# Layer-norm rows split in token layout and turned by DMA transposes, host layouts with long runs, and a new order, in a macaron block on eight cores

## The chip, the cores and the metric

One Trainium2 chip, eight NeuronCores. Each core runs the same program on its own sequence of 1,024 tokens, and nothing passes between the cores. The metric is the device time of the slowest core in microseconds (us), lower is better.

## What is computed

Per core, for x of 1024 x 256 (float32):

```
x = x + 0.5 * ffn(layernorm(x))
x = x + attention(layernorm(x))
x = x + 0.5 * ffn(layernorm(x))
ffn(y)       = (silu(y @ Wg.T) * (y @ Wu.T)) @ Wd.T          # 256 -> 768 -> 256, integer weights / 127
attention(y) : qkv = y @ Wqkv + b; q', k' = elu(q)+1, elu(k)+1; 16 heads of 16
               out = (causal sum of q'.k' v) / (q' . cumsum(k') + 1e-6) @ Wo + bo
layernorm(y) = (y - mean) / sqrt(var + 1e-5)
```

Float32 operands go to TensorE as two float16 halves: hi = float16(a), lo = float16(a - hi). A gate or up tile is four matmuls (two halves of the rows, two blocks of 128 of the contraction), a projection six.

## The kernel before, in words

The 1,024 tokens are two halves of 512. A half has four tiles of 128 tokens, which form two pairs. Three stages with two halves each give six layer norms, numbered 1 to 6: 1 and 2 before the first feed-forward, 3 and 4 before the attention, 5 and 6 before the second feed-forward. Odd numbers are the first half of the tokens.

A layer norm is made in token layout (128 tokens on the partitions): `ln_stats` (L712, VectorE) four statistics and six tiny operations, `pow_rstd` (L352, GpSimd) the power, `ln_apply` (L744, VectorE) the normed rows `xn`, float32. The matmuls want the features on the partitions. So `transpose_xn` (L1157, TensorE) turns each pair with four float32 transposes of 128 x 128 through the identity into a PSUM bank, `copy_xt` (L465, ScalarE) writes hi from that bank to `xT16`, and `lo_of_xt` (L755, VectorE) writes lo. `wait_xt` (L1151) is TensorE's wait for both ahead of the first matmul that reads them.

The feed-forward has 24 steps n (0 to 5, 6 to 11, 12 to 17, 18 to 23: one group of six per half and stage). A step is `gate_up(n, 0)` and `gate_up(n, 1)` (L1171) on TensorE into two PSUM banks, `silu_of` (L473, ScalarE), `gate_times_up` (L764, VectorE), then the hi half on ScalarE (`hi_of_h`, L480) and the lo half on GpSimd (`lo_of_h`, L376), and `down(n)` (L1198), eight matmuls. The gate of step n+1 waits for the silu of step n, the up of step n+1 for the product of step n.

The attention has, per half, `project_qk` (L1229) and `project_v` (L1250), elu and +1 in parts on ScalarE and VectorE, `transpose_k` (L1267), eight chunks of 128 tokens (n = 0 to 7) with `score` (L1280, two parts), `mask` (L832) and `values` (L1340), the sums of earlier chunks (`key_values` L1303, `copy_kv` L525, `states` L846, `past` L1322), and the denominators (`denominators` L1360, `reciprocals` L862, `repeat_rden` L548, `spread` L1376), `normalise` (L873) and `output` (L1386) with `attention_residual` (L887).

Every engine has one order written out by hand in its `program`: GpSimd L392, ScalarE L582, VectorE L990, TensorE L1404. Semaphores connect them; an instruction that waits holds back everything behind it on its engine. SyncE issues all DMAs: the loads of x, the weights and the biases at the start, and four stores of 256 KB at the end. Ahead of the stores it waits for a decision (`largest`, L948, six reductions over weights and one bias on VectorE, and `count_hits`) by which a second, unsplit program would follow; with these inputs it does not run.

Of the kernel before, what the change touches and what calls it, by code (L numbers as in the profile page):

```python
# [71 lines left out]
def build(nc, x, w_gate, w_up, w_down, w_qkv, b_cols, b_v, w_out, b_out, out):  # L72
    x_t = x.rearrange("(h t p) e -> h p t e", h=2, p=P)
    out_t = out.rearrange("(h t p) e -> h p t e", h=2, p=P)

    with ExitStack() as ctx:
# [14 lines left out]
        bqk = sb("bqk", [P, 4])  # L91
        minus_bqk = sb("minus_bqk", [P, 4])
        bqk_up = sb("bqk_up", [P, 4])
        bv = sb("bv", [P, E])
        bo = sb("bo", [P, E])
# [15 lines left out]
        ones = sb("ones", [P, HALF])  # L111
# [27 lines left out]
        xn = sb("xn", [P, T, E])  # L139
        xT = sb("xT", [P, 2, KE, HALF])  # L140
# [21 lines left out]
        no_state = sb("no_state", [P, GROUP])  # L162
# [45 lines left out]
        xt_lo_done = sem("xt_lo_done")  # L208
        gate_done = sem("gate_done")
# [59 lines left out]

        def decision(eng):  # L270

            eng.wait_ge(branch_ready, 1)
            return eng.value_load(use_split[0:1, 0:1], min_val=0, max_val=1)
# [20 lines left out]
        def _(sp):  # L294
            def load_gate_up(i):
                cols = PARTS[i]
                for j, (dst, src) in enumerate(((wg, w_gate), (wu, w_up))):
                    sp.dma_start(dst[:, :, cols].bitcast(I32),
                                 src[:, cols].rearrange("(k p) n -> p k n", p=P)).then_inc(gate_up_loaded[j][i], 16)

            def load_x(h):
                for i in range(2):
                    sp.dma_start(xin[:, h, 2 * i:2 * i + 2], x_t[h, :, 2 * i:2 * i + 2]).then_inc(x_loaded[h][i], 16)
# [4 lines left out]
            sp.dma_start(wd[:, :, :].bitcast(I32),  # L308
                         w_down.rearrange("(k p) n -> p k n", p=P)).then_inc(w_down_loaded, 16)
            load_x(1)  # L310
            sp.dma_start(bqk[:, :], b_cols).then_inc(biases_loaded, 16)
            sp.dma_start(bv[:, :], b_v.broadcast_to([P, E])).then_inc(biases_loaded, 16)
            sp.dma_start(bo[:, :], b_out.broadcast_to([P, E])).then_inc(biases_loaded, 16)
            for i, (dst, src) in enumerate(((wqkv, w_qkv), (wo, w_out))):
                sp.dma_start(dst[:, :, :], src.rearrange("(k p) n -> p k n", p=P)).then_inc(att_w_loaded[i], 16)

            def program(split, b):
                for h in range(2):
                    for i in range(2):

                        sp.wait_ge(res_done, b * N_DN + (4 + 2 * h + i + 1 + 2))
                        sp.dma_start(out_t[h, :, 2 * i:2 * i + 2], xr[:, h, 2 * i:2 * i + 2]).then_inc(x_stored[h], 16)
# [9 lines left out]

            within_limits = decision(sp)
# [6 lines left out]
        def _(pool):  # L340
# [6 lines left out]
            nc.gpsimd.memset(ones[:, :], 1.0)  # L347
# [44 lines left out]
            def program(split, b):  # L392
# [9 lines left out]
                lo_of_h(split, b, 5)  # L402
                lo_of_h(split, b, 6)
                lo_of_h(split, b, 7)
                pow_rstd(ln + 3)
                lo_of_h(split, b, 8)
                add_b_out(b, 0)
                lo_of_h(split, b, 9)
                lo_of_h(split, b, 10)
                lo_of_h(split, b, 11)  # L410
                second_heads(b, 0, 0)
                second_heads(b, 0, 1)
                pow_rstd(ln + 4)
                head_sums(b, 0, 0)
                head_sums(b, 0, 1)
                add_b_out(b, 1)
# [9 lines left out]
                lo_of_h(split, b, 12)  # L426
# [3 lines left out]
                lo_of_o(split, b, 7)  # L430
                lo_of_h(split, b, 13)
                lo_of_h(split, b, 14)
                pow_rstd(ln + 6)
                lo_of_h(split, b, 15)
                if split:
                    choice.append(decision(pool))
                lo_of_h(split, b, 16)
# [1183 lines left out]
```

## Time and profile before

| | |
|---|---|
| runs shown, us | 148.41, 149.2, 149.5 (median 149.2) |
| the profiled execution's own time, us | 148.04 |
| its span, slowest core, us | 146.0 (the others 143.9 to 145.0) |
| granted TensorE clock, mean of a core | 0.992 to 0.999 of full speed |
| TensorE matmul busy | 127.8 us (88%) |
| VectorE busy | 106.5 us (73%) |
| ScalarE busy | 69.0 us (47%) |
| GpSimd busy | 58.6 us (40%) |
| HBM read, written | 4.72 MB, 1.05 MB |

The busy shares are means over the whole span. The span is cut to instructions of one core; the time also has what lies around them. Between the last load (24 us) and the first store (131 us) the program moves no data by DMA.

### The profile page before, as it was taken

What the parts mean: (1) busy time and instruction counts of PE and PEld (TensorE: products, weight loads), DVE (VectorE), ACT (ScalarE), POOL (GpSimd) and SP (SyncE); (2) the same over time, 40 slices, a digit from 0 to 9 for tenths busy, and PEclk for the clock granted to TensorE, in tenths of its full rate; (3) what the DMA queues carried; (4) which work ended last, traced back from release to release, by engine and by line L of the source; (5) the groups of instructions that cost most, each with busy time, mean ns of one, the idle gap of its engine ahead of it and who ended that gap; (6) DMA issues with size and microseconds to landing.
All of it is one profiled execution on the core that took longest, in us unless ns stands there. A gap on an engine that the chain in (4) does not pass through costs nothing.

```text
span 146.0 us, 4564 instructions; the slowest of 8 cores (143.9 to 146.0 us)
## 1 busy us (share of the span) xinstructions
PE 127.8 (88%) x1947; PEld 81.1 (56%) x1947; DVE 106.5 (73%) x251; ACT 69.0 (47%) x123; POOL 58.6 (40%) x58
## 2 busy tenths in 40 slices
PE   6947799979979999789998979898979969999970
PEld 2334353646634487564766867695456527565660
DVE  7962698969887389996738977999986886344350
ACT  4065437633538992337479613651318314543510
POOL 8710365335657650236830690200128553063600
PEclk9999999999999999999999999999999999999998
DMA  4699880000000000000000000000000000004004
GB/s 141 157 291 250 184 257 16 4 0 0 0 0 4 2 0 0 0 4 4 7 4 4 4 0 4 4 4 4 0 4 0 4 2 0 4 0 146 0 7 150
DMA packets 5048, 6.11 MB, mean 42 GB/s; under 512 B 416, under 2 KB 4256, under 8 KB 5024
## 3 DMA queue, kind: packets, MB, share of 16 engines
q1 hardware_dynamic: 5024, 5.77, 14.2%
q8 instruction: 17, 0.28, 0.9%
q14 instruction: 7, 0.06, 0.2%
HBM read 4.72 MB, written 1.05 MB: 40 GB/s over the span
## 4 chain that ended last, share of the span: by engine, by line
PE 54%; DVE 14%; issue 11%; POOL 7%; DMA 4%; ACT 4%; SPq 1%; POOLq 0%; DVEq 0%; ACTq 0%
PE ps L1143 29%; PE ps L1223 10%; DMA wu<-w_up 4%; PE ps L1167 4%; PE ps L1298 3%; PE ps L1353 3%; PE ps L1335 3%; DVE stats L726 3%; POOL hT L374 2%; POOL oT L389 2%; DVE scores L841 2%; DVE xr L787 2%; POOL hT L381 2%; DVE h L771 1%; ACT silu L477 1%
## 5 line engine op out<-in xcount | busy, mean ns | idle before, releaser
L381 POOL TENSOR_TENSOR hT<-h,hT 128x512 f16<-128x512 f32 x22 | 26.2, 1193 | 43.3 <-ACT hT L485 43.3
L1143 PE MATMUL ps<-xT,wg 128*128 128x512 f16 (+1 forms) x100 | 24.8, 371 | 2.7 <-ACT xT L470 1.2
L771 DVE SCALAR_TENSOR_TENSOR h<-ps,silu 128x512 f32<-128x512 f32 x24 | 16.5, 688 | 14.1 <-PE ps L1143 5.8
L1143 PE MATMUL ps<-xT,wu 128*128 128x512 f16 (+1 forms) x100 | 24.9, 371 | 1.7 <-DVE h L771 1.6
L477 ACT ACTIVATE silu<-ps 128x512 f32<-128x512 f32 x24 | 14.3, 594 | 24.4 <-PE ps L1143 24.4
L1223 PE MATMUL ps<-wd,hT 128*128 128x256 f16 x192 | 23.6, 273 | 0.0
L1223 PEld LDWEIGHTS ps<-wd,hT 128*128 128x128 f16 x192 | 18.8, 98 | 5.3
L485 ACT ACTIVATE hT<-h 128x512 f16<-128x512 f32 x24 | 14.9, 625 | 14.2 <-DVE h L771 14.1
L1143 PEld LDWEIGHTS ps<-xT,wu 128*128 128x128 f16 x100 | 9.1, 98 | 12.4 <-DVE h L771 3.5
L1143 PEld LDWEIGHTS ps<-xT,wg 128*128 128x128 f16 x100 | 9.3, 98 | 11.7 <-ACT xT L470 1.5
L356 POOL TENSOR_TENSOR rstd<-var_eps,minus_half 128x4 f32<-128x4 f32 (+1 forms) x7 | 6.6, 938 | 15.4 <-DVE var_eps L741 15.4
L1298 PE MATMUL ps<-qz,hT 32*64 32x128 f32 x256 | 10.8, 280 | 1.1 <-DVE scores L841 0.6
L374 POOL TENSOR_TENSOR hT<-hT,kcum 128x512 f32<-128x512 f32 x4 | 6.8, 1709 | 12.0 <-DVE kcum L828 12.0
L1143 PE MATMUL ps<-xT,wqkv 128*128 128x512 f16 x48 | 11.0, 379 | 0.1
L841 DVE TENSOR_TENSOR scores<-ps,causal_sub 128x1024 f32<-128x1024 f32 x8 | 9.7, 1212 | 1.3 <-PE ps L1298 1.3
L1167 PE MATMUL ps<-ident,xn 128*128 128x128 f32 x48 | 7.3, 280 | 3.3 <-DVE xn L751 3.3
L1298 PEld LDWEIGHTS ps<-qz,hT 32*64 32x64 f32 x256 | 6.9, 131 | 4.2 <-issue 2.2
L760 DVE TENSOR_TENSOR xT<-ps,xT 128x512 f16<-128x512 f32 x12 | 7.6, 677 | 2.1 <-ACT xT L470 2.0
L470 ACT ACTIVATE xT<-ps 128x512 f16<-128x512 f32 x12 | 6.8, 592 | 4.9 <-PE ps L1167 4.9
L1167 PEld LDWEIGHTS ps<-ident,xn 128*128 128x128 f32 x48 | 5.2, 140 | 6.2 <-issue 5.2
L1353 PE MATMUL ps<-scores,v_tok 64*32 64x64 f32 x512 | 6.9, 224 | 1.4 <-issue 1.2
L751 DVE TENSOR_SCALAR xn<-xr,mean,rstd 128x256 f32<-128x256 f32 x16 | 7.3, 509 | 1.0 <-POOL rstd L356 1.0
(114 smaller groups left out, 194.0 us busy)
## 6 DMA issues: line engine op xcount, KB each, us to landing
xin<-x SPq DMA_DIRECT2D x4, 256.0 KB, 7.6
out<-xr SPq DMA_DIRECT2D x4, 256.0 KB, 2.5
wd<-w_down SPq DMA_DIRECT2D x1, 768.0 KB, 13.5
wqkv<-w_qkv SPq DMA_DIRECT2D x1, 768.0 KB, 10.2
wg<-w_gate SPq DMA_DIRECT2D x1, 512.0 KB, 8.7
wu<-w_up SPq DMA_DIRECT2D x1, 512.0 KB, 10.6
wg<-w_gate SPq DMA_DIRECT2D x1, 256.0 KB, 6.3
wu<-w_up SPq DMA_DIRECT2D x1, 256.0 KB, 6.5
```

Of the source, the lines that this page charges most:

```text
L374: nc.gpsimd.tensor_tensor(z[:, h, f, :], qT[:, h, f, :], kcum[:, h, f, :], ALU.mult).then_inc(z_done, 1)
L381: nc.gpsimd.tensor_tensor(hT16[:, s // KF, s % KF, 1, :], h32[:, n % 2, :], hT16[:, s // KF, s % KF, 0, :], ALU.subtract).then_inc(h_lo_do ...
L477: nc.scalar.activation(silu[:, n % 2, :], ps[:, GATE, :], ACT.Silu, scale=W_SCALE / XN_UP).then_inc(silu_done, 1)
L485: nc.scalar.activation(hT16[:, s // KF, s % KF, 0, :], h32[:, n % 2, :], ACT.Copy).then_inc(h_hi_done, 1)
L760: nc.vector.tensor_tensor(xT16[:, h, :, 1, tok], ps[:, XT_BANK[(at - 1) % N_LN] + i, :].rearrange("p (k n) -> p k n", k=KE), xT16[:, h, :, ...
L771: nc.vector.scalar_tensor_tensor(out=h32[:, n % 2, :] if split else hT[:, s // KF, s % KF, :], in0=ps[:, UP, :], scalar=W_SCALE * (H_UP if ...
L841: nc.vector.tensor_tensor(scores[:, n % 3].rearrange("p w g f v q -> p (w g f v) q"), ps[:, SC:SC + 2, :].rearrange("p w (x q) -> p (w x) ...
L1143: last = nc.tensor.matmul(dst, stationary, moving, start=(i == 0), stop=(i == len(terms) - 1))
L1167: last = nc.tensor.transpose(ps[:, XT_BANK[(at - 1) % N_LN] + i, col:col + P], xn[:, t, f * P:f * P + P], ident[:, :])
L1223: last = nc.tensor.matmul(dst, part, (wd16 if split else wd)[:, k, :], start=(k == 0 and r == 0 and t % 2 == 0), stop=(k == KF - 1), skip_ ...
L1298: last = nc.tensor.matmul(ps[a * SUB:a * SUB + SUB, SC + g % 2, col:col + P], kT[rows, n // T, f, at:at + SUB], qz[rows, n // T, f, :, at: ...
L1353: last = nc.tensor.matmul(ps[GROUP * g:GROUP * g + GROUP, NUM + a, col:col + SUB], v_padded(keys, n, 8 * f + 2 * g + v), scores[keys, n % ...
```

## The change

Five things are done.

1. For layer norms 2 to 6 of the split program the TensorE transposes are gone. `copy_xt` now writes hi from `xn` to a new float16 tile `xn16` in token layout, `lo_of_xt` writes lo beside it, and SyncE turns each tile of 128 tokens with one DMA transpose of 128 x 512 float16 (four blocks of 128 x 128: two feature blocks, hi and lo) straight into `xT16`. That is four DMA transposes per layer norm and 20 in all. Layer norm 1 stays as it was.
2. On the host x, the output and the weights are laid out so that each partition reads or writes one run (2 KB to 6 KB instead of 1 KB to 3 KB), and the three bias loads become one.
3. The eight matmuls with a zero state in `past` are left out (chunk 0 of the first half has no past), and the tiles `no_state` and `ones` with their memsets.
4. The orders of all engines are new. Among them: `masks` ahead of the first `ln_stats` on VectorE; `largest(0)` ahead of `gate_times_up(0)`; `largest(1)` ahead of `attention_residual` of the first half; down 0 to 5 in one run behind step 5; `project_v` ahead of down 8 to 11.
5. The unsplit program gets an order of its own (`program_again`), not run here.

```
+        xn16 = sb("xn16", [P, T, KE, 2, P], FP16)
 ...
         # SyncE, behind the loads
+            def turn_xn(h, at, i):
+                if i == 0 and at in (3, 4):
+                    sp.wait_ge(gate_done, KF * (at - 2))
+                    sp.wait_ge(up_done, KF * (at - 2))
+                if i == 0 and at in (5, 6):
+                    sp.wait_ge(proj_done, 4 * (at - 4))
+                    sp.wait_ge(vp_done, 2 * (at - 4))
+                sp.wait_ge(xn_lo_done, 2 * (at - 2) + i + 1)
+                for t in (2 * i, 2 * i + 1):
+                    sp.dma_start_transpose(xT16[:, h, :, :, t * P:t * P + P].rearrange("p k s n -> p (k s) n"),
+                                           xn16[:, t].rearrange("p k s e -> p (k s e)")).then_inc(xn_turned[i], 16)
+            for at in range(2, N_LN + 1):
+                for i in range(2):
+                    turn_xn((0, 1, 0, 1, 0, 1)[at - 1], at, i)
             within_limits = decision(sp)
 ...
         # ScalarE, copy_xt
+                if by_dma(split, at):
+                    act.wait_ge(xn_ready, 2 * (at - 1) + i + 1)
+                    if at > 2:
+                        act.wait_ge(xn_turned[i], 32 * (at - 2))
+                    nc.scalar.activation(xn16[:, 2 * i:2 * i + 2, :, 0, :],
+                                         xn[:, 2 * i:2 * i + 2, :].rearrange("p t (k e) -> p t k e", k=KE),
+                                         ACT.Copy).then_inc(xn_hi_done, 1)
+                    return
 ...
         # VectorE, lo_of_xt
+                    if by_dma(split, at):
+                        dve.wait_ge(xn_hi_done, 2 * (at - 2) + i + 1)
+                        nc.vector.tensor_tensor(xn16[:, 2 * i:2 * i + 2, :, 1, :],
+                                                xn[:, 2 * i:2 * i + 2, :].rearrange("p t (k e) -> p t k e", k=KE),
+                                                xn16[:, 2 * i:2 * i + 2, :, 0, :], ALU.subtract).then_inc(xn_lo_done, 1)
+                        return
 ...
         # TensorE
             def wait_xt(split, at, pair=1):
+                if by_dma(split, at):
+                    for i in range(pair + 1):
+                        pe.wait_ge(xn_turned[i], 32 * (at - 1))
+                    return
 ...
             def transpose_xn(split, at, i):
+                if by_dma(split, at):
+                    return
```

The new order of TensorE after the first output projection, and of VectorE between that and the use of layer norm 5 (other parts are of the same kind):

```
TensorE: score 4,0  key_values 1,0..3  score 4,1  spread 1,0  spread 1,1  score 5,0 5,1  past 1,0 1,1  score 6,0
         values 4,0  score 6,1  past 1,2 1,3  score 7,0  values 4,1  score 7,1  values 5,0 5,1  gate_up 12,1 12,0
         values 6 7  gate_up 13,1 13,0  count_hits  output 1,0 1,1  gate_up 14,0 14,1 15,0  down 12  gate_up 15,1
         down 13  gate_up 16,0 16,1  down 14  gate_up 17,0 17,1  down 15  gate_up 18,0 18,1  down 16 ...
VectorE: largest 1  reciprocals 1  attention_residual 0,0 0,1  ln_stats 5  mask 4  states 1  ln_apply 5,0  mask 5
         ln_apply 5,1  lo_of_xt 5,0 5,1  mask 6  largest 2  largest 3  mask 7 ...
```

## Rows read from the trace of the kernel before

**Rows 1.** The waits of TensorE: who waited <- for what: us in total, times, longest.

```profile
PE ps L1167 <- DVE xn L751: 3.3, 5, 1.1
```

**Rows 2.** The chain that ended last, in order: start us, us, what.

```profile
25.03 1.17 PE ps L1167 x8
...
28.94 1.08 issue
...
95.99 0.60 PE ps L1298 x16
...
99.69 0.59 PE ps L1353 x40
...
120.44 1.21 PE ps L1167 x8
...
123.40 1.73 PE ps L1143 x8
125.13 0.87 PE ps L1223 x8
```

**Rows 3.** Timeline of the first half's projections: start, us, engine, line, operation.

```profile
45.98 5.54 PE L1143 MATMUL ps<-xT,wqkv 128*128 128x512 f16 x24
```

**Rows 4.** Timeline of the two output projections and the last residual.

```profile
85.69 2.78 PE L1143 MATMUL ps<-wo,oT 128*128 128x256 f16 x24 [0.89 <-POOL oT L389]
...
111.05 2.79 PE L1143 MATMUL ps<-wo,oT 128*128 128x256 f16 x24
...
141.22 1.29 DVE L787 SCALAR_TENSOR_TENSOR xr<-ps,xr 128x512 f32<-128x512 f32 x2 [0.92 <-PE ps L1223]
```

**Rows 5.** DMA issues: line, count, KB each, median us from issue to landing.

```profile
out<-xr SPq DMA_DIRECT2D x4, 256.0 KB, 2.5
```

**Rows 6.** Timeline of SyncE, which issues every DMA.

```profile
1.75 0.46 SPq L298 DMA_DIRECT2D wg<-w_gate  x1
...
4.30 3.33 SPq L303 DMA_DIRECT2D xin<-x  x2
```

**Rows 7.** Timeline of VectorE from the fifth layer norm on.

```profile
90.32 1.34 DVE L726 BATCH_NORM_STATS2 stats<-xr 128x6 f32<-128x256 f32 x4
...
92.31 0.16 DVE L741 SCALAR_TENSOR_TENSOR var_eps<-dev,gap 128x4 f32<-128x4 f32 x1
...
93.61 1.38 DVE L751 TENSOR_SCALAR xn<-xr,mean,rstd 128x256 f32<-128x256 f32 x4
...
95.21 1.22 DVE L857 TENSOR_TENSOR_SCAN state<-resume,kv 128x512 f32<-128x512 f32 x1
...
96.35 1.26 DVE L760 TENSOR_TENSOR xT<-ps,xT 128x512 f16<-128x512 f32 x2
...
99.19 1.21 DVE L841 TENSOR_TENSOR scores<-ps,causal_sub 128x1024 f32<-128x1024 f32 x1
```

**Rows 8.** Timeline of VectorE, sixth layer norm.

```profile
118.73 2.21 DVE L751 TENSOR_SCALAR xn<-xr,mean,rstd 128x256 f32<-128x256 f32 x4 [0.48 <-POOL rstd L356]
```

**Rows 9.** Groups of instructions by form: busy us, mean ns, idle before.

```profile
L771 DVE SCALAR_TENSOR_TENSOR h<-ps,silu 128x512 f32<-128x512 f32 x24 | 16.5, 688 | 14.1 <-PE ps L1143 5.8 <-POOL hT L381 4.6 <-ACT silu L477 3.2
...
L954 DVE TENSOR_REDUCE absmax<-wg 128x1 f32<-128x1536 int32 x1 | 1.7, 1741 | 0.0
```

**Rows 10.** Timeline of the first 16 us.

```profile
3.59 0.75 DVE L726 BATCH_NORM_STATS2 stats<-xin 128x6 f32<-128x256 f32 x2
...
8.76 0.63 ACT L457 ACTIVATE wu<-wu 128x512 f16<-128x512 int32 x1
...
13.92 0.69 DVE L941 CAST wu<-wu 128x1024 f16<-128x1024 int32 x1 [2.73 <-DMA wu<-w_up]
...
15.27 1.04 PE L1143 MATMUL ps<-xT,wu 128*128 128x512 f16 x4 [1.38 <-DVE h L771]
```

**Rows 11.** Timeline of the masks on VectorE, first and last instruction.

```profile
26.02 0.14 DVE L916 TENSOR_TENSOR index_sub<-in_quad,quad_sub 128x1 f32<-128x1 f32 x1
...
28.69 0.11 DVE L929 MEMSET resume<- 128x64 f32 x1
```

More of the change, by code:

```diff
@@ L268, in wait_lo, with by_dma, xt_count @@
                 eng.wait_ge(h_lo_done, 2 + n + 1 - sum(k < n for k in LO_ON_VECTOR))
+        def by_dma(split, at):
+            return split and at > 1
+        def xt_count(at, i):
+            b, stage = divmod(at - 1, N_LN)
+            return i + 1 if b == 0 else 2 + 2 * stage + i + 1
         def decision(eng):
@@ L425, in program @@
                 pow_rstd(ln + 5)
-                lo_of_h(split, b, 12)
+                add_b_out(b, 1)
                 lo_of_o(split, b, 4)
@@ L991, in program @@
                 ln = b * N_LN
+                if split:
+                    masks()
                 ln_stats(xin[:, 0], ln + 1, 0, x_loaded[0])
@@ new lines, in program @@
+                states(b, 0)
+                lo_of_xt(split, 1, ln + 4, 0)
+                lo_of_xt(split, 1, ln + 4, 1)
+                mask(b, 1)
+                reciprocals(b, 0)
+                mask(b, 2)
+                min_of(b, 1, 1)
+                q_or_k(b, 1, 0)
+                q_or_k(b, 1, 1)
+                mask(b, 3)
+                min_of(b, 1, 3)
+                q_or_k(b, 1, 2)
+                scan(b, 1, 0)
+                q_or_k(b, 1, 3)
+                scan(b, 1, 1)
@@ new lines, in program @@
+                mask(b, 4)
+                states(b, 1)
+                ln_apply(xr[:, 0], ln + 5, 0)
+                mask(b, 5)
+                ln_apply(xr[:, 0], ln + 5, 1)
+                lo_of_xt(split, 0, ln + 5, 0)
+                lo_of_xt(split, 0, ln + 5, 1)
+                mask(b, 6)
+                if split:
+                    largest(2, wd[:, :, :].bitcast(I32))
+                if split:
+                    largest(3, wqkv[:, :, :])
+                mask(b, 7)
+                if split:
+                    largest(NL - 1, bv[:, :])
+                    largest(4, wo[:, :, :]).then_inc(limits_ready, 1)
@@ L1446, in program @@
                 gate_up(split, b, 11, 0)
+                down(split, b, 7)
                 gate_up(split, b, 11, 1)
@@ L1469, in program @@
                 key_values(b, 0, 3)
-                score(b, 2, 0)
-                project_qk(split, b, 1, 0)
-                project_qk(split, b, 1, 1)
-                score(b, 2, 1)
+                denominators(split, b, 0)
+                score(b, 1, 0)
+                score(b, 1, 1)
                 past(b, 0, 0)
@@ L1619 @@
     r = run_bass_kernel_spmd(nc, in_maps, core_ids=list(range(CORES)))
-    return np.stack([r.results[core]["out"] for core in range(CORES)])
+    got = np.stack([r.results[core]["out"] for core in range(CORES)])
+    return got.transpose(0, 1, 3, 2, 4).reshape(CORES, L, E)
```

778 lines of the change are left out of this document (586 added, 192 removed).

## The prediction

> **What bounds the kernel now.** I read the busy shares, TensorE's waits, the chain that ended last and then the timeline of each stage. TensorE is busy 127.8 of 146.0 us, and after 15 us the chain mostly runs through it: two gate or up products of four matmuls take 1.73 us, a down step 0.87, a score part 0.60, and 40 of the 128 value instructions of a chunk 0.59 [rows 2]. The reader should see that the transposes stand in this chain, as 1.02 to 1.21 us for each of layer norms 2 to 6, and that they are also where TensorE waits longest: 3.3 us for normed rows [rows 1, 2]. Still, TensorE has little slack to give: a change can win its own removed work and a few waits, unless VectorE, which is busy nearly throughout the attention, stands in the way. Everything else is checkpoints: the first projection starts at 45.98, the output projections at 85.69 and 111.05, the last residual at 141.22 [rows 3, 4].
>
> **What goes.** Layer norms 2 to 6: five times about 1.1 us of TensorE (1.17 and 1.21 shown) [rows 2], 5.5 us. Waits for normed rows behind it, about 2.3 of the 3.3 us (1.0 belongs to layer norm 1, which stays) [rows 1]. Eight matmuls with the zero state: 0.3 us at the rate of their neighbours, a guess between 0 and 0.5. The masks on VectorE, 26.02 to 28.80, leave a place where TensorE stood still 1.08 us [rows 2, 11]. Together 9 us of gross gain. Longer runs help only where a load is waited for: VectorE waited 2.7 us for a weight [rows 10], but in the new order it has other work there, so I take 0 (between 0 and 1 us).
>
> **What comes.** ScalarE and VectorE do the same number of passes over the same 128 x 512 elements, now from SBUF and not PSUM; the only row is the old one, 1.26 us for two lo halves [rows 7], and I take it unchanged (a quarter less or more would be 0.3 us per layer norm on the path). New is the time T from the last lo half to the landing of that pair's two turns. No row shows a DMA transpose. The nearest: an issue on SyncE costs 0.46 us, and 256 KB, twice the bytes, land 2.5 us after their issue [rows 5, 6]. Four turns issue back to back from the first pair's lo half on, and the second pair's follows 0.63 later [rows 7]: the last issue starts 3 x 0.46 - 0.63 = 0.75 after it, so T = 0.75 + 2.5 = **3.2 us**. Lower end 2.5 (the first issue not behind others). Upper end: with the queue full an issue cost 3.33 / 2 = 1.67 us [rows 6], T = 5.0 - 0.6 + 2.5 = 6.9. I take the 3.2, as the queue is empty here. SyncE itself has nothing else to issue between loads and stores.
>
> Is T hidden? I added, for each layer norm, VectorE's work up to the last lo half and then TensorE's work up to the reader.
> - **Norm 5**, from the end of the first output projection: residual 0.2 + 0.69, statistics to variance 2.17 (90.32 to 92.49), mask 4 1.21, states 1.5, apply 0.69, mask 5 1.21, apply 0.69, lo 1.26, so 9.6 us [rows 7, 9]. Before the gate products TensorE then needs mask 6 (1.21), two score parts (1.2) and three value parts (1.4) [rows 2, 7]: **3.8 us** of cover.
> - **Norm 6**: from the second output projection 0.9 + 2.2 to the variance, 1.1 for the power or step 14's product, 2.2 for apply as measured there [rows 8], two lo halves and step 15's product 2.0: 8.2. Up 16 waits for product 15 until about 7.6; then two and a half pairs of products and two down steps (4.35) end at 11.95 [rows 2, 9]: **3.7**.
> - **Norm 4**: after its lo halves mask 1 (1.2), the reciprocals and their repetition (1.9), a spread (0.5): **3.7**.
> - **Norm 3**: twelve gate or up products and two down steps, 12.1 us, with VectorE needing some 9: about **4**.
> - **Norm 2**: six down steps and one up, 6.1 us, against four applies (2.2), three passes of 0.69: 4.3, so only **1.8**. Here TensorE waits 3.2 - 1.8 = 1.4 us, but in the steps behind it VectorE is late anyway (statistics of norm 3 now stand ahead of product 6), which takes most of that back.
>
> So at T = 3.2 four of five are covered with 0.5 to 1 us to spare; if the cover goes, each us costs four to five.
>
> **Start.** `masks` (2.8 us between its ends [rows 11], of which I count 2.4, since some passes overlap the loads' arrival) now run ahead of the first statistics, which began at 3.59 [rows 10]. They then start at 6.0, and the normed rows are up to 2.4 us later, 1.8 by my sum. Of that 0.8 was slack, since ScalarE converted weights till 9.4 ahead of its first copy [rows 10]. `largest(0)`, 1.74 us [rows 9], ends near 14.7, where the old order waited for the weight until 13.92 [rows 10]. Product 0 and up 1 then move from 15.27 to about 15.5: **+0.2**. Queued behind masks are statistics, apply and lo; behind `largest(0)` product 0, for which TensorE waits.
>
> **The sum by checkpoints.** I added the rows' durations along the new orders, letting each engine take its next instruction when engine and inputs are free. Up 1: +0.2. Step 6: 31.75, level with before (six down steps instead of four, one step fewer). First projection: 45.2 against 45.98, **-0.8**. End of the first output projection: 86.7 with `transpose_k` and denominators done (1.5 us) and two score parts open (1.2), against 88.4 (85.69 + 2.8): **-2.0**. The second: 109.3, with three products of 0.87 fewer done, against 113.8: **-1.8**. Behind it norm 6 no longer takes 1.2 us and its wait of 1.1: 121.2 at step 18, end of TensorE 138.7, where the last residual began at 141.22 [rows 4]: **-2.5 us**. Of 9 us gross, 6.5 are eaten: VectorE's chains (residual, statistics, masks, apply) set the pace where TensorE got faster, its late start of norm 4 too, since down 8 to 11 now come behind `project_v`. GpSimd's queue is passed by `add_b_out` and powers without delay to others. Span 146.0 - 2.5 = 143.5. The profiled execution took 148.04, 1.2 below the median of 149.2, so I subtract from the median: **146.7 us**.
>
> TensorE turned eight blocks in 1.21 us [rows 2]. The Trainium skill (VectorE: DVE Perf Modes, "The three transpose paths") gives 1309 ns for a 128 x 128 bf16 transpose by DMA and 390 ns by TensorE, and speaks against the change; by it 16 blocks of a layer norm in a row would be 20.9 us, and the sum would come out above 200 us, by my estimate. The sum above stands on the rows for issue and landing alone.
>
> **Rivals.**
> - **The turns are slow.** Place: SyncE's issues and their landing, ahead of `project_qk`, `gate_up` 6, 12 and 18. With issue cost c and landing L, T = 3c - 0.63 + L. Break-even with before is at about 3.7 + 2.5 / 4.3 = 4.3 us, slower by 1% at 4.6. For: no row of a transpose, and issues of 1.67 us exist [rows 6]. Against: those had a full queue before them. Price at c midway, 1.06: T = 5.0, four times 1.3 and about 1 at norm 2, 6.2 us: **152.9**. Chance 0.25.
> - **The turns go block by block, one behind the other.** At c = 1.67, T = 6.9: four times 3.2 and 3.7 at norm 2, 16.5: **163**. [...] Nothing here supports it; chance 0.05.
> - **VectorE takes all of it.** Masks and `largest(0)` at the start cost their full 1.8, and the moved reductions and scans delay masks: 149.2 - 2.5 + 1.6 + 1 = **149.3**. For: VectorE waits for few things in the attention. Against: 9 us gross. Chance 0.15.
> - **More is kept.** Only TensorE's removed work and waits count, VectorE keeps up: 149.2 - 6 = **143**. Chance 0.05.
>
> Forecast 0.5. About 1% (1.5 us) is what a measurement of this kernel can tell from no change. Of the forecast 0.42 are faster by more, 0.08 within; with the rivals faster is 0.47, within 0.23, slower 0.30. The range takes in the 143.5 of short turns and the slow turns' price: 143.5 to 153.5. The forecast's own range is 144 to 148.
>
> **What would show it.** TensorE has eight transposes of normed rows, not 48 instructions of them; an issue of about 0.46 us and landing of 2.5 us or less; TensorE's wait for turns only ahead of step 6 and under 1.5 us; first statistics near 6 us; checkpoints as above. I am wrong if turns take over 4 us from the last lo half, or if the waits on VectorE's products grow in the feed-forward steps.

## The result, and the profile after

The change made the kernel slower: **170.8 us** (median, 170.1 to 171.3) against 149.2 us, a ratio of 1.145 with an interval of 1.139 to 1.152. The forecast was 146.7, its range ended at 153.5, and the slow-turn rival, whose place was right, was priced at 152.9. The cores' spans are 162.6 to 168.4 us; the one below is the slowest.

From the page of the changed kernel: busy time, TensorE's granted clock in 40 slices, DMA packets, and the DMA transposes (count, median us from issue to landing). Then all 20 transposes of the line that issues them (ns of one issue: min/median/max).

```profile
PE 134.7 (80%) x1891; PEld 81.9 (49%) x1891; DVE 114.0 (68%) x250; ACT 69.4 (41%) x123; POOL 59.0 (35%) x57
...
PEclk9987999978999999969879999965558999999999
...
DMA packets 13721, 8.74 MB, mean 52 GB/s; under 512 B 11136, under 2 KB 11648, under 8 KB 13696
...
xT<-xn SPq DMA_TRANSPOSE x20, 2.5
```

```profile
L350 SPq DMA_TRANSPOSE xT<-xn x20: 1174/1237/3226, 29.3 to 143.7; - x20
...
DMA to landing us min/median/max: 2.4/2.5/5.1
```

The median landing is the 2.5 us that I had taken from a store [rows 5]; the largest is 5.1. The issue is not what I took: 1.24 us in the median against 0.46 [rows 6]. And although 40 transposes have left TensorE, it is busy for longer, 134.7 us against 127.8. Its clock row tells why: slices of 5 and 6 in the second half, where the kernel before had 9 in every slice but the last.

TensorE's waits (who <- for what: us in total, times, longest), which answer to [rows 1]:

```profile
PE ps L1449 <- issue: 6.2, 3, 2.9
PE ps L1449 <- DMA xT<-xn: 4.6, 2, 3.2
PE ps L1479 <- DVE xn L937: 3.6, 2, 3.3
PE ps L1651 <- DVE state L1051: 2.8, 2, 2.1
PE ps L1449 <- DVE h L965: 2.7, 4, 1.3
PE ps L1613 <- POOL qz L390: 1.8, 1, 1.8
```

The first two are the turns, 10.8 us together. The three named "issue" are those ahead of steps 6, 12 and 18 (2.88, 1.98 and 1.30 us, each ending where a norm's last turn lands), and the two named DMA are those of the projections (1.46 and 3.19). The third is the start: its 3.3 us stand ahead of norm one, because the masks run first. The last one is new, and so is the wait for the state, 2.1 us in its longest piece.

How late a turn is can be read at norm four. The timeline of VectorE (its two lo halves), SyncE (four issues) and TensorE (the first projection of the second half; start us, us):

```profile
72.93 1.26 DVE L948 TENSOR_TENSOR xn<-xn 128x512 f16<-128x512 f32 x2
...
73.68 7.01 SPq L350 DMA_TRANSPOSE xT<-xn  x4
...
82.08 2.52 PE L1449 MATMUL ps<-xT,wqkv 128*128 128x512 f16 x8 [3.19 <-DMA xT<-xn]
```

From the last lo half (74.19) to TensorE's start 7.9 us go by; I had T = 3.2. At norm two it is 5.3 us (lo half to 30.50, step 6 at 35.79), at norm three 5.9. The four issues of the norms take 5.10, 5.01, 7.01, 6.32 and 5.03 us together. Norm five is the latest of all, 8.5 us from its last lo half (113.79) to the reader. Its issues on SyncE, the landings of its four turns and its reader on TensorE:

```profile
113.08 6.32 SPq L350 DMA_TRANSPOSE xT<-xn  x4
...
DMA to landing us min/median/max: 2.5/4.0/4.4
...
122.29 1.86 PE L1449 MATMUL ps<-xT,wu 128*128 128x512 f16 x4 [1.98 <-issue]
```

The two norms turned inside the attention, four and five, stand apart from the others: one issue of each is long (3.23 and 2.54 us), and five of their eight turns land only 3.9 to 5.1 us after their issue starts, where all twelve turns of norms two, three and six land in 2.4 to 2.5. No run shows what makes them slower there.

The checkpoints, each the row that answers to one of before [rows 3, 4] (the projections, the two output projections, the last residual):

```profile
52.03 2.32 PE L1449 MATMUL ps<-xT,wqkv 128*128 128x512 f16 x10 [1.46 <-DMA xT<-xn]
...
99.54 2.79 PE L1449 MATMUL ps<-wo,oT 128*128 128x256 f16 x24
...
129.91 2.79 PE L1449 MATMUL ps<-wo,oT 128*128 128x256 f16 x24
...
163.58 1.29 DVE L981 SCALAR_TENSOR_TENSOR xr<-ps,xr 128x512 f32<-128x512 f32 x2 [0.92 <-PE ps L1538]
```

Against the walk of the prediction (45.2, 86.7, 109.3, 138.7 for the end of TensorE) the kernel is 6.8 us late at the projections, 15.6 at the end of the first output projection (102.3), 23.4 at that of the second (132.7) and 24.9 where the last residual starts (163.6). Two thirds of the miss appear between the projections and the second output, in the attention.

### The profile page after: what moved, and what is told of

The parts are those of the page before. It is cut to its first block, busy times and chain, and to the rows that moved or that the text cites. A ratio compares the mean times of both kernels' runs of the same rounds, so it can differ in the third digit from the quotient of the medians.

```text
span 168.4 us, 4475 instructions; the slowest of 8 cores (162.6 to 168.4 us)
## 1 busy us (share of the span) xinstructions
PE 134.7 (80%) x1891; PEld 81.9 (49%) x1891; DVE 114.0 (68%) x250; ACT 69.4 (41%) x123; POOL 59.0 (35%) x57
## 4 chain that ended last, share of the span: by engine, by line
PE 41%; DVE 28%; issue 12%; SPq 6%; DMA 4%; POOL 3%; ACT 2%; DVEq 0%
PE ps L1449 27%; SPq L350 6%; PE ps L1538 5%; DMA xT<-xn 4%; DVE xn L937 4%; PE ps L1613 4%; PE ps L1669 3%; DVE hT L1002 3%; DVE stats L909 2%; DVE kcum L1022 2%; DVE h L965 2%; PE ps L1632 2%; DVE o L1076 2%; DVE scores L1035 1%; POOL rstd L378 1%
## 5 line engine op out<-in xcount | busy, mean ns | idle before, releaser
L1449 PE MATMUL ps<-xT,wg 128*128 128x512 f16 (+1 forms) x100 | 27.4, 402 | 5.5 <-issue 4.2
L1449 PE MATMUL ps<-xT,wu 128*128 128x512 f16 (+1 forms) x100 | 27.0, 396 | 4.7 <-DVE h L965 2.7
L1449 PE MATMUL ps<-xT,wqkv 128*128 128x512 f16 x48 | 12.5, 415 | 5.0 <-DMA xT<-xn 4.6
L1613 PE MATMUL ps<-qz,hT 32*64 32x128 f32 x256 | 13.0, 322 | 2.9 <-POOL qz L390 1.8
L378 POOL TENSOR_TENSOR rstd<-var_eps,minus_half 128x4 f32<-128x4 f32 (+1 forms) x7 | 6.6, 938 | 17.9 <-DVE var_eps L924 17.9
L411 POOL TENSOR_TENSOR oT<-o,oT 128x256 f16<-128x256 f32 x8 | 5.2, 671 | 20.3 <-ACT oT L658 20.1
L390 POOL TENSOR_TENSOR qz<-hT,parity 128x512 f32<-128x512 f32 x4 | 5.5, 1382 | 18.3 <-DVE hT L1002 18.3
L545 ACT ACTIVATE xn<-xn 128x512 f16<-128x512 f32 x10 | 6.3, 630 | 10.2 <-DVE xn L937 10.1
L992 DVE TENSOR_SCALAR elu_m<-ps,bqk_up 128x512 f32<-128x512 f32 x4 | 3.0, 750 | 11.0 <-PE ps L1449 10.5
L1449 PEld LDWEIGHTS ps<-xT,wqkv 128*128 128x128 f16 x48 | 4.6, 103 | 11.9 <-issue 6.7
L1651 PE MATMUL ps<-hT,state 32*32 32x64 f32 x240 | 6.8, 299 | 2.8 <-DVE state L1051 2.8
```

The source lines that it names most:

```text
L378: nc.gpsimd.tensor_tensor(rstd[:, part], var_eps[:, part], minus_half[:, part], ALU.pow).then_inc(rstd_ready, 1)
L1449: last = nc.tensor.matmul(dst, stationary, moving, start=(i == 0), stop=(i == len(terms) - 1))
L1613: last = nc.tensor.matmul(ps[a * SUB:a * SUB + SUB, SC + g % 2, col:col + P], kT[rows, n // T, f, at:at + SUB], qz[rows, n // T, f, :, at: ...
L1651: last = nc.tensor.matmul(ps[rows, NUM + a, c * P + f * SUB:c * P + f * SUB + SUB], before, qT[rows, h, f, at:at + SUB], start=first, stop ...
```

## The experiments

All ratios are to the kernel before.

### What a turn costs by itself

Nothing but DMA transposes on SyncE, with waits only between the groups: four of 1 block of 128 x 128 float16, four of 2, four of 4, two of 8, two lone ones of 4. Nothing of the kernel is computed.

> Nothing of the block is computed: only DMA transposes of float16 from one tile, 4 of one 128 x 128 block, 4 of two blocks, 4 of four, 2 of eight, then two of four blocks with a wait after each, and two stores. Theory A, SyncE writes a turn out piece by piece: one issue costs about 0.46 us plus 0.2 us per block, so 0.65, 0.85, 1.25 and 2.05 us, and landing is about 2.5 us for each size. Theory B, a turn has a fixed price: about 1.2 us for each size. Theory C, the issue is short and the 1.24 us seen in the changed kernel comes from the crossbar taking data: here the first issue of a group is short and only the later ones are long.

The line's 16 issues, and the first group of the timeline (four transposes of one block):

```profile
L96 SPq DMA_TRANSPOSE dst<-src x16: 1182/1232/1334, 4.1 to 29.8; - x16
...
DMA to landing us min/median/max: 2.3/2.4/3.3
```

```profile
4.10 5.00 SPq L96 DMA_TRANSPOSE dst<-src  x4
```

The issue took 1.18 to 1.33 us whether it turned one block or eight; landing was 2.3 us for one block, 2.4 to 2.5 for four, 3.2 to 3.3 for eight. The issue price is one of the instruction, not of the block: theory B of the text above; eight blocks land 1 us later than one. The Trainium skill (VectorE: DVE Perf Modes, "The three transpose paths") has 1309 ns for one 128 x 128 block of bf16 by DMA. Here the issue of one instruction (1.18 to 1.33 us) is near that figure, and its landing (2.3 us for one block) is above it. The other seven blocks add nothing to the issue, so the estimate of 20.9 us per layer norm in the prediction went wrong in multiplying the figure by the blocks.

### One turn for a pair

```
-    for t in (2 * i, 2 * i + 1):
-        sp.dma_start_transpose(xT16[:, h, :, :, tile t], xn16[:, t])     # 4 blocks
+    sp.dma_start_transpose(xT16[:, h, i], xn16[:, i])                    # 8 blocks, xT16 laid out by pair
```

> The changed kernel with one DMA transpose of eight blocks per pair and not two of four (10 turns instead of 20; the halves of the rows lie in pairs so that the target is one run). The run of turns alone gave 1.23 to 1.33 us an issue and 3.2 us to landing for eight blocks. Theory A (issue price c of each turn): from the last lo half to landing 1.25 - 0.63 + 3.2, some 3.8 us instead of 5.2 to 8.3, so 9 to 13 us less: 158 to 162 us. If the turns were all that was wrong with the forecast, 147 to 149. Theory B (size counts, not number): no gain, 168 to 172.

Measured 159.5 us (five runs, one of them at 167.0), 1.079 [1.068, 1.089]: ten fewer issues are worth **11.3 us**, or 6.7 points of the ratio, nearly half of the loss. It is about what TensorE had waited for turns, 10.8 us. The two issues of a norm now take 2.5 to 2.7 us, and landing is later. All ten turns, then the landings of norm four's two:

```profile
L349 SPq DMA_TRANSPOSE xT<-xn x10: 1217/1306/1378, 29.4 to 130.1; - x10
...
DMA to landing us min/median/max: 3.2/3.3/5.1
...
DMA to landing us min/median/max: 4.7/4.9/5.1
```

```profile
69.09 2.64 SPq L349 DMA_TRANSPOSE xT<-xn  x2
```

From the last lo half to the landing that is 5.5 us at norm four (69.61 to 75.1) and 4.7 at norm five, where the landings are again the long ones, and 3.3 to 4.0 at the other three. Of waits for turns TensorE has one left, 1.1 us at norm two. By the prediction's own formula (some 3.7 us of cover, so 1.8 and 0.9 us bare at norms four and five) this version should have stood near 150. It is 10 us above. So the turns are about half the story.

### More and smaller turns, hi first

Forty turns of two blocks, the hi blocks issued before the lo half is made.

> The changed kernel with each turn cut in two, one for the hi half as soon as ScalarE has written it and one for the lo half: 40 turns of two blocks. Theory A (a fixed 1.2 us per turn): eight issues of a layer norm last 9.9 us, start about 1.3 us earlier, so the last landing comes some 3.5 us later: 180 us or more. Theory B (price by block): issues of about 0.85 us and an early start, 165 to 168 us.

Measured 193.9 us, 1.309 [1.296, 1.322]. Twice the issues, 23 us more: what counts is the number of issues on SyncE's queue, and an early start doesn't pay for a second instruction.

### The other halves of the change alone

**Host layouts and the skipped zero state**, in the kernel before:

> The kernel before, with its order and its TensorE transposes, and only the host layouts and the skipped zero state. By the prediction 0.3 us less for the zero state and 0 to 1 us less for the loads: 148.2 to 149 us. If the longer runs matter at the start, where ScalarE waits 5.8 us for a weight, up to 2 us less: 147.

148.0 us, 0.994 [0.990, 0.998]: a gain of 0.6%, about what I had put on the two.

**The turns with the orders of before** on all four compute engines:

> The changed kernel with DMA turns, layouts and skipped zero state, but the four engines' orders of the kernel before. Theory A (turns): the old order left 1.3 to 3 us between the copies and their readers where a turn takes 5.6 us or more, so every layer norm waits 3 to 5 us: 168 to 178 us, no better than the new order. Theory B (the new order is at fault): under 156 us.

186.7 us, 1.257 [1.246, 1.267]. TensorE's waits:

```profile
PE ps L1447 <- issue: 17.6, 3, 7.1
PE ps L1447 <- DMA xT<-xn: 13.2, 2, 7.4
```

The whole turn lies bare at each norm, 6 to 7 us, 30.8 in all, and that is more than I had expected. The new order does hide most of it: TensorE's wait for turns falls to 10.8 us, and the time by 16.

**The new order with TensorE's transposes**, first at the places that the change leaves them, which are too early for their rows (TensorE waited 14.8 us for `xn`), then where the rows are ready:

```
+ down 0; transpose_xn(2, 0); down 1, 2; transpose_xn(2, 1) ... down 6; transpose_xn(3) ... denominators(0); transpose_xn(4)
+ past(1, 1); transpose_xn(5, 0); score 6,0; values 4,0; transpose_xn(5, 1) ... gate_up 16,0; transpose_xn(6)
```

> The changed kernel with its new order, layouts and skipped zero state, but TensorE turns the rows of all layer norms again as before (layer norm 3's two pairs one after the other on TensorE, and norm 4's copies ahead of copy_den on ScalarE, so that no engine waits in a circle). Theory A, the 21.6 us come from the DMA turns and what they do to the clock: 146 to 151 us, granted clock 0.99 again. Theory B, the new order is at fault (VectorE's chains late): 160 us or more.

> The changed kernel's order and layouts with TensorE turning the rows again, and the transposes now at the places of the new order where the normed rows are just ready (behind down 0 and 2, down 6, the denominators, past 1,1 and score part 6,0 with values 4,0, and gate 16). Theory A (the turns are the cause, the new order is sound): 148 to 153 us. Theory B (the new order by itself is slower, by GpSimd's and VectorE's queues in the attention): 158 to 168.

179.6 us, 1.202 [1.189, 1.214], and 167.1 us, 1.126 [1.113, 1.140]. **The new order costs 12.6% with no DMA turn in it**, at these places of the transposes. It was made for work that comes back late, and gives up more than it hides. Within this order the pair's turn is a gain: 1.079. The pair's turn in the old order was not run.

### Is it the granted clock?

A row of windows (us; busy PE, PEld, DVE, ACT, POOL with counts; granted clock, DMA share, GB/s) of the changed kernel, and one of the pair kernel:

```profile
72.00:77.00 5.00, 4.27 (x159) 3.68 (x158) 4.10 (x6) 1.37 (x2) 0.00 (x0) 0.66 0.53 57
110.00:127.00 17.00, 14.90 (x418) 10.10 (x422) 10.85 (x14) 2.83 (x5) 0.00 (x0) 0.51 0.27 33
```

```profile
101.00:115.00 14.00, 13.30 (x328) 9.13 (x328) 11.03 (x14) 2.23 (x4) 0.00 (x0) 0.51 0.34 40
```

0.51 is the lower of the two levels, 1.2 GHz, for 17 and 14 us on end. On the profiled slowest core of the kernel before, no microsecond stood below 1.00 ahead of the last stores. The falls come behind waits, and in stretches in which the new order has scores, past and values with few projections or gate products between them; which of the two brings them is not parted here. Under the lower clock 64 small matmuls of `past` took 1.94 us, where 128 took 2.20 before.

First, matmuls of zeros in the places where TensorE waits (68 of them, nothing read):

> The changed kernel with matmuls of zeros on TensorE where it waits: 14 more at the start, 12, 6, 14, 8 and 5 ahead of the reads of layer norms 2 to 6, and 9 ahead of past of the second half. They write banks that are free then. Theory A (waits let the clock fall, and TensorE then works at half speed behind them): mean clock back to 0.97 or more, 159 to 164 us. Theory C (the clock only falls where nothing is waiting for TensorE): the clock rises but the time stays at 168 to 172.

171.2 us, 1.162 [1.149, 1.174]: the mean granted clock of the cores rose from 0.908 to 0.938, which is some 10 us less at 1.2 GHz, and the time stayed. Later, with the pair's turn and the two repairs below, 29 of them (6.2 us) strewn through the small matmuls:

> As with both edits, and 29 full-size matmuls of zeros (128x512, about 0.21 us each at 2.4 GHz, 6.2 us in all) are strewn in groups of two to four between the small-tile matmuls of the two attention halves, into banks that nobody reads then. They compute nothing that is used. Theory A (stalls bring the clock down; with the stalls gone nothing is left to hold up): 3 to 6 us slower than with both edits alone. Theory B (runs of small-tile matmuls bring it down): the stretches at 1.2 GHz in the attention go, worth about 10 us, less the 6 us of the zeros where TensorE is not waiting: 2 to 6 us faster than with both edits alone.

158.7 us, 1.073 [1.070, 1.077], against 158.3 without. The windows of the second half's attention, without the zeros and with them:

```profile
98.00:118.00 20.00, 16.96 (x501) 11.26 (x500) 16.38 (x20) 3.70 (x9) 3.44 (x2) 0.74 0.21 30
```

```profile
98.00:118.00 20.00, 17.28 (x533) 10.71 (x532) 16.56 (x22) 4.12 (x10) 3.44 (x2) 1.00 0.18 30
```

The clock is full here (over the whole kernel 0.978 against 0.943, mean of the cores), VectorE does the same 16.4 to 16.6 us of work in 20 us, TensorE stands idle for about as long (2.7 us against 3.0), and nothing ends sooner. Either the zeros took what the clock gave back, or the chain through VectorE would not have let the time fall anyway; this run doesn't part the two. What the low clock costs can also be read where cores run the same kernel in the same execution and fall for different times. Span and mean granted clock of three cores of the changed kernel (core 2 kept the clock best, core 0 with core 4 worst, core 1 took longest):

```profile
core 0: 165.9 us, clock 0.897
core 1: 168.4 us, clock 0.909
core 2: 162.6 us, clock 0.945
```

A mean of 0.909 over 168.4 us is 2 x 0.091 x 168.4 = 30.6 us at the lower level, 0.945 is 17.9: 12.7 us more of it on core 1 than on core 2, and 5.8 us of time, 0.46 for each. Up to the first output projection core 1 is 2.4 us behind (99.5 against 97.1), at the second 5.6, at the last residual 5.6. But core 0 had 34.2 us at 1.2 GHz, the most of all, and is only 3.3 us behind core 2: 0.20 for each. Other kernels scatter in the same way: 0.35 us for each us at 1.2 GHz in the new order with TensorE's transposes (165.4 us at 0.893, 159.6 at 0.941), 0.48 or 0.22 with both repairs (156.4 at 0.935 or 154.1 at 0.932, against 151.9 at 0.964), and next to nothing in the pair kernel (155.7 at 0.910, 155.6 at 0.933). So the price is not one number, and the time of a core is not given by how long it runs at 1.2 GHz. One place shows the price by itself, in a kernel of the last section (the last stage new, TensorE's transposes). Behind the same wait core 0 falls and core 1 does not:

```profile
117.44 1.89 PE L1451 MATMUL ps<-xT,wu 128*128 128x512 f16 x4 [2.87 <-DVE h L966]
119.12 1.74 PE L1543 MATMUL ps<-wd,hT 128*128 128x256 f16 x8
120.70 1.03 PE L1451 MATMUL ps<-xT,wg 128*128 128x512 f16 x4
```

```profile
117.13 1.04 PE L1451 MATMUL ps<-xT,wu 128*128 128x512 f16 x4 [2.88 <-DVE h L966]
118.00 1.04 PE L1543 MATMUL ps<-wd,hT 128*128 128x256 f16 x8
118.87 1.03 PE L1451 MATMUL ps<-xT,wg 128*128 128x512 f16 x4
```

The first rows are core 0 (granted 0.57 from 117 to 121 us), the others core 1 (1.00): the same products take 1.89 and 1.74 us instead of 1.04. Core 0 was 0.3 us behind at the wait and is 1.8 behind at the last residual (145.78 against 143.96): 3.4 us at 1.2 GHz cost 1.5 us, 0.44 each. At half the clock a stretch can lose at most half its length, and this one, in which TensorE waits for nothing, is near that. By all these pairs **0 to 0.48 us are lost for each us at 1.2 GHz**. By this estimate the changed kernel's 30.6 us at 1.2 GHz (its cores' mean is the same) are at most 15 of the 21.6 us by which it is slower than before, and the pair kernel's 25 us could be anything up to all of its 11; the shares stay open. Two things speak for a small share in the pair kernel: its relatives below have between 7 and 25 us at 1.2 GHz and all stand within 0.5 us of one another, and the zeros, 10.8 us fewer at 1.2 GHz for 6.2 us of work at most, bought nothing.

### The two faults that the trace shows

```
 start:   masks() and largest(0) behind lo_of_xt(2, 1) and ln_stats(3), not ahead of ln_stats(1)
 GpSimd:  second_heads(0,1) ahead of lo_of_h(11) and head_sums(0,0); add_b_out(1) waits for the second state scan
```

> The pair turns (159.46 us), with the causal masks and the first of the four weight limits moved on VectorE's queue to behind the lo halves of norm two and the statistics of norm three, where they stand beside the first downs; the first layer norm then starts first, as in the kernel before. Theory A (each stall of TensorE costs its own length and, behind it, a stretch at the lower granted clock): the first transposes come at about 7.9 us in place of 10.1, the fall to 1.2 GHz at 12 to 15 us is gone, and the time falls by 2.3 us of wait and about 1.5 us of clock, less 1.3 us if the masks now hold the second norm up: 156 to 158 us. Theory B (only the stall itself counts, and what VectorE does not do at the start it does later, ahead of norm two or three): 157.5 to 159.5 us.

> The pair turns (159.46 us), with two edits of GpSimd's queue: both second_heads of the first half stand ahead of lo_of_h 11 and head_sums(0,0), so that the first score need not wait 1.8 us for qz; and add_b_out(1) waits until VectorE's second state scan is done, so that the two do not run side by side (the scan took 3.26 us beside it and 1.2 us alone). Theory A (stalls bring the granted clock down): both waits go (1.8 and about 2.0 us), and with them the stretches at 1.2 GHz at 63 to 73 and 101 to 114 us, worth about 5 us each: 148 to 153 us. Theory B (the long run of small-tile matmuls, scores, past and values with no projection between them, brings the clock down whether or not TensorE waited before it): the waits go and the lower clock stays, 155 to 157.5 us. Theory C (VectorE sets the pace there, the waits come back under another name): 158 to 160 us.

> The pair turns (159.46 us) with both edits, of the start and of GpSimd's queue. Theory A (stalls bring the clock down): 145 to 150 us, at or under the kernel before (149.2). Theory B (runs of small-tile matmuls bring it down): 153 to 156 us. Theory C (the waits come back under other names): 157 to 160 us.

158.6 us (1.073), 158.8 (1.074) and 158.3 (1.071 [1.068, 1.075]). Each edit did in its place what it was made for. Here is the scan beside GpSimd's sum in the pair kernel, and then both with the edit (one fence for each kernel):

```profile
98.39 3.26 DVE L1050 TENSOR_TENSOR_SCAN state<-resume,kv 128x512 f32<-128x512 f32 x1
...
98.08 2.48 POOL L383 TENSOR_TENSOR xr<-xr,bias 128x1024 f32<-128x1024 f32 x1
```

```profile
99.30 1.23 DVE L1051 TENSOR_TENSOR_SCAN state<-resume,kv 128x512 f32<-128x512 f32 x1
100.45 2.75 DVE L937 TENSOR_SCALAR xn<-xr,mean,rstd 128x256 f32<-128x256 f32 x2
...
100.61 2.44 POOL L383 TENSOR_TENSOR xr<-xr,bias 128x1024 f32<-128x1024 f32 x1 [1.58 <-DVE state L1051]
```

The scan is back at 1.23 us, and the two applies behind it take 2.75 us in place of 0.70: the collision has moved, not gone. The Trainium skill (SBUF — State Buffer, "SBUF: two separate sides") has VectorE and GpSimd share a pair of ports that one instruction holds from its start to its end, on VectorE's side where it has two inputs in SBUF or runs in one of its faster modes; the trace agrees, as 2.0 us are added to the scan and to the applies that stand beside the 2.44 to 2.48 us sum. At the start the wait for `xn` is gone (2.9 us), and instead TensorE waits 4.6 us for VectorE's products where it waited 2.6, since the masks are now in their way. On GpSimd's side the wait for `qz` (1.8 us) has become one for masked scores (5.1 us in all). In the pair kernel and then in the one with both edits:

```profile
PE ps L1478 <- DVE xn L936: 3.2, 2, 2.9
PE ps L1448 <- DVE h L964: 2.6, 4, 1.3
...
PE ps L1618 <- POOL qz L389: 1.8, 1, 1.8
```

```profile
PE ps L1619 <- DVE scores L1035: 5.1, 3, 2.6
PE ps L1449 <- DVE h L965: 4.6, 5, 2.1
```

Together they gain 0.7 points, about 1 us out of the 5 that the waits had seemed to hold, and not clear of the pair kernel's interval. That is theory C, the waits come back under other names.

### Which stage holds the loss?

The two orders have done the same work on every engine at two points: behind the 12th product, and near the second output projection. So one kernel can have the new order, with pair turns, in one stage, and the old one with TensorE's transposes in the others.

```
 h_1: first stage new (norms 2, 3 turned)    h_23: all but the first new (4, 5, 6)
 h_3: last stage new (norm 6)                h_13: all but the attention new (2, 3, 6)
```

> The new order on every engine up to the 12th product of gate and up, with norms two and three turned by DMA transposes of a pair each, and from there the order of before with TensorE's transposes for norms four to six. Theory A (the first stage loses little: the pair kernel stood at 48.1 us at the 12th product, before at 47.4): 148 to 149.5 us. Theory B (the place where the loss shows is later than where it is made, the residual rows of the second half are late): 152 to 156 us.

> The order of before up to the 12th product of gate and up, with TensorE's transposes for norms two and three, and the new order from there with norms four to six turned by DMA transposes of a pair each. Theory A (the loss of the pair kernel, 12 us, is made between the 12th and the 13th product, in the two attention halves): 157 to 159 us. Theory B (it is made in the first stage and only shows there): 149 to 153 us.

> The order of the kernel before on every engine up to the second output projection, with TensorE's transposes for norms two to five, and from there the new order with norm six turned by two DMA transposes of a pair each; host layouts and the skipped zero state as in the run that had them alone (148.0 us). Theory A (the last stage is where the new order gains: from the 13th product of gate and up to the end the pair kernel took 35.7 us against 38.2 before): 145.5 to 146.5 us. Theory B (each turn costs its wait wherever it stands, and the new order gains nothing): 148.5 to 151 us.

> The first and the last stage in the new order with norms two, three and six turned by DMA transposes of a pair each, and the attention between them, norms four and five with it, in the order of before with TensorE's transposes. Theory A (the attention's new order is the whole of the loss): 145.5 to 147.5 us, under the kernel before. Theory B (the stages do not add): 150 us or more.

Measured: h_1 151.0 us, 1.018 [1.009, 1.028]; h_23 155.9, 1.052 [1.042, 1.062]; h_3 152.4, 1.032 [1.022, 1.043]; h_13 154.3, 1.042 [1.033, 1.051]. The four runs of h_3 spread from 150.6 to 153.7 us, and by the two lowest alone it would stand near 1.021. I had expected the attention to hold it all, by the checkpoints. It doesn't. Against the 0.994 of the old order with the same layouts, the first stage costs 2.4 points, the last 3.8 (2.7 by the two lowest), the attention (h_23 less h_3) 2.0 (3.1). The sum, 8.2, is nearly the pair kernel's 8.4 (h_3 drops out of it). Taken from h_13, the attention holds 3.7 points, and h_13 is 1.4 below its own sum, so they add only roughly; with intervals of a point on each side, which stage costs most is not shown.

Are these the turns or the order? The same two with TensorE's transposes:

> As h_1 (first stage in the new order, 1.0182 of before), but norms two and three are transposed by TensorE, at the place in the new order where their rows are ready. Theory A (the order is what costs in the first stage, by TensorE's filler work and the queues): the same as h_1 or slower, by the 2 us of transposes that come back, 150.5 to 153 us. Theory B (the turns, some 4 us from the lo half to the landing, are what costs): 147.5 to 149.5 us.

> As h_3 (last stage in the new order, 1.0323 of before), but norm six is transposed by TensorE. In h_3 TensorE waited 2.9 us for the 15th product of gate and up, which VectorE's new order puts behind the second output projection's residual and the statistics of norm six. Theory A (that order costs): the same as h_3 or slower by the 1 us of transposes, 151 to 154 us. Theory B (the turn costs): 147.5 to 149.5 us.

152.2 us, 1.030 [1.025, 1.035], and 153.3, 1.038 [1.033, 1.044]. **The order costs in the first and in the last stage, with or without turns**; with the pair's turn both are some 0.6 to 1.2 points better, which these intervals don't part. The clock has a small part of it (some 5 us at 1.2 GHz in the first, 3 to 4 in the last, mean of the cores), not all: the two cores that kept 1.00 in the last one took 148.7 and 148.5 us, against 143.9 to 146.0 before. This is the plainest sign that the order costs with the clock full. In h_3 one piece of it can be seen. TensorE's timeline, the up product of step 15 behind its longest wait:

```profile
118.31 1.89 PE L1451 MATMUL ps<-xT,wu 128*128 128x512 f16 x4 [2.87 <-DVE h L966]
```

VectorE's new order has product 14 behind the second output's residual and the statistics of norm six, so that it ends at 118.2 where the old order with the same layouts has it at 111.3. That is the price of starting norm six early enough for a turn. (At the joint of h_3 the comparison of the limits had to move behind product 13, and the joints may cost or save some tenths themselves.)

## Why the prediction was wrong

- **Place of the risk: right in part.** The first rival put it at SyncE's issues and landing, and the issue price is what broke. **Landing 2.5 us: right in the median**, and in norms two, three and six; in norms four and five, inside the attention, most turns took 3.9 to 5.1 us. That the borrowed row, a store of another size, has the same 2.5 us is luck.
- **Issue cost c, the mis-sized term.** 0.46 us, taken from a plain load with an empty queue [rows 6]; measured 1.24 in the kernel and 1.23 alone, whatever the number of blocks. In the prediction's own formula T = 3 x 1.24 - 0.63 + 2.5 = 5.6 us, and measured were 5.3, 5.9 and 5.3 at norms two, three and six, but 7.9 and 8.5 at four and five, with an issue of 3.23 and 2.54 us among the four and the long landings. The rival's midway value (1.06) was nearer, but at 5.6 its sum gives only 156 (152.9 and five times 0.6). One turn for a pair took away 11.3 us. The rival of turns block by block stood on a price for each block; issues of 1.18 to 1.33 us for one block and for eight rule that out.
- **The formula itself.** It treats a norm's lateness as T less its cover, and two covers were added wrongly. Norm three's twelve products and two down steps, 12.1 us, less VectorE's 9 are 3.1, not about 4, which is already under T = 3.2. Norm six's terms add up to 8.4, not 8.2, and the 4.35 us are one and a half pairs of products with two down steps, not two and a half. These are tenths beside a T that was off by 2.1 to 5.3. Nor does the formula know that VectorE waits too for what TensorE has not done; with the turns' waits gone in the pair kernel, 10 us of loss were left.
- **The walk by checkpoints: wrong, the second failed step.** It let the new order reach each checkpoint 0.8 to 2.5 us earlier at T = 3.2. With TensorE's transposes the new order is 12.6% slower, and the pair kernel, whose turns are hardly waited for, 7.9%. The rows of before could not carry this walk through another order of four engines: it missed the start (masks: I had 0.2 us, up 1 came 1.2 later than before and TensorE waited 3.3), the shared times of VectorE and GpSimd (2.0 us), and the places where a product falls behind norm work (7 us later for product 14 in the last stage). The third rival named VectorE, at 149.3 for 2.5 us of delay; most of the waits that are left in the pair kernel are for VectorE's results, which speaks for its mechanism, but its price was a quarter of what is left.
- **"GpSimd's queue is passed without delay": wrong.** 1.8 us of TensorE for `qz`, and 2.0 us on VectorE's scan beside `add_b_out`. Repairing both gained 0.7 points together with the start, which is within the noise.
- **The clock: not foreseen, its share open.** The waits of the new order (for turns, `qz`, the state, `xn`) and its runs of small matmuls went with falls to 1.2 GHz for up to 17 us on end, some 30 us in all, by the estimate above at most 15 of the 21.6 us. Where TensorE has nothing to wait for behind the fall, a wait costs itself and up to half of the slow stretch behind it. I had read that the clock was full in the kernel before, and took every duration from it as given.
- **Removed work: right in size, buried.** Of 48 transposes of normed rows, 7.3 us of TensorE, eight are left with 1.4 (0.63 and 0.72 us); I had 5.5 us less. In the new order that is a gain only with one turn for a pair (1.079 against 1.126 with TensorE's transposes, 1.145 with two turns for a pair).

What stays open is how the new order's loss parts into clock and chain, which moves inside each stage cost how much, and why the turns are slower inside the attention. Undoing two of the moves changed the waits and hardly the time, so it can't be read off a list of waits.

## What to carry to other kernels

Measure an instruction that the trace does not show alone before the order of a whole kernel is built on it. A DMA transpose had one issue price for one to eight blocks here, so turn many blocks in one; and its price alone was not its price among other work, so read it again in the kernel. An order that hides a latency has a price too; test it with the old operation in place, and test each half of a change alone. Where four engines hand work round, a wait that is removed can come back at the next engine, as it did here; and the granted clock may fall behind a new wait. Read the clock and the span of every core, not of two: one pair alone would have priced the fall at 0.46 us for each, another at next to nothing.

## What the runs showed of the hardware

- A DMA transpose from SBUF to SBUF took SyncE 1.18 to 1.33 us to issue for 1, 2, 4 or 8 blocks of 128 x 128 float16, and 2.3 to 3.3 us to land, with nothing else running. On the slowest cores of the kernels this held for norms two, three and six; in the two norms inside the attention, nine of twelve turns (five of eight with four blocks, all four with eight) took 3.9 to 5.1 us to land, and two issues took 2.54 and 3.23.
- A scan of 128 x 512 took 1.22 us alone and 3.26 beside a GpSimd sum of two SBUF operands; two applies took 0.70 and 2.75.
- TensorE's granted clock stood at 1.2 GHz for 14 and 17 us on end while it worked mostly on small matmuls, 64 of them in 1.94 us where 128 took 2.20 at 2.4 GHz; 29 full-size matmuls of zeros in the attention halves of a like kernel held it at 2.4 GHz in the second one. Each us at 1.2 GHz cost between nothing and 0.48 us of time, by pairs of cores, and 0.44 in the one stretch that shows it by itself. Two cores of one execution could part after the same wait of 2.9 us, one at 1.2 GHz and one at 2.4.
